# Norm and routing of the first image made inside the last head group of a convolution, attention and experts kernel

## The chip, the cores and the metric

The kernel runs on the eight cores of one Trainium2 chip. Each core computes two of the sixteen images and shares nothing with the others. The metric is the time of the slowest core in microseconds of device time: 1115.49 us is the median of three runs of the kernel before (1114.94 to 1116.01). Lower is better.

A core has five engines with a queue of instructions each: TensorE (PE; its weight loads are PEld), VectorE (DVE), ScalarE (ACT), GpSimd (POOL) and SyncE (SP), which here only issues DMAs. Each runs its own queue in order; they wait for each other by semaphores, which the program sets by hand (`wait_ge`, `then_inc`).

## The reference

Three blocks follow each other. Cut to what matters here:

```python
x = conv_block(x)                      # two binarised 3x3 convolutions, residual, clip
t = to_tokens(x)                       # (16, 1024, 64): 1024 tokens of 64 features per image
t = t + attention(_ln_t(t), ...)       # 4 attention sublayers, an FFN after the 2nd and the 4th
t = t + experts(_ln_t(t), ...)         # below
x = from_tokens(t)

def experts(x, Wg, bg, W1, b1, W2, b2):          # 8 experts, the best 2 per token
    top_w, top_i = top_k(x @ Wg + bg, 2)
    w = dense(softmax(top_w), top_i)             # (tokens, 8), two entries not zero
    return sum(w[:, e:e+1] * (gelu(x @ W1[e] + b1[e]) @ W2[e] + b2[e]) for e in range(8))
```

An attention sublayer has eight heads of 32 features and three branches for each token: attention to the means of blocks of 4 tokens, attention to its own block and the one best other block, and attention to itself and the token before; a sigmoid gate weighs the three. `_ln_t` is a plain layer norm. The part that this change moves is `_ln_t(t)` ahead of the experts and the routing (`top_k` and `softmax`), of the first of the core's two images only.

## The kernel before, in words

Three stages are three blocks of the program: `conv_phase`, `attention_phase`, `experts_phase`. A block begins when all engines have ended the one before.

**The attention stage** goes through 16 head groups, `gi` = 0 to 15 (`GIS`): 4 sublayers x 2 images x 2 groups of 4 heads. Groups 12 and 13 are the first image's last sublayer, 14 and 15 the second image's. A group has 12 steps (`UNITS`), one for each of its units: a unit is one head and 4 or 2 tiles of 128 tokens. The work on a unit runs over four steps, as a pipeline (`step`, `behind`). In step k TensorE makes the scores of unit k (L1093, L1095), VectorE their maximum (`unit_max`, L1322), and ScalarE splits the maximum in two parts. In the next step TensorE makes the transposed scores (`scores_t`, L1107 to L1114) and ScalarE the exponential and the marks of the best block; in the one after, TensorE makes the compressed output (L1144) and the first hit; in the third TensorE gathers the chosen keys and values (L1165), ScalarE copies the values (L839), VectorE multiplies the keys (L1335) and sums them to scores (L1342). TensorE's scores of step k+1 wait for the maximum of step k (`max_ready`), since both use one PSUM bank. So VectorE's order within a step matters: what stands ahead of `unit_max` puts off TensorE's next step.

**Beside it**, in steps 3 to 11, the softmax and the weighted values of the group before are made. `softmax_inputs`, `softmax_sums` and `softmax_weights` are VectorE's (steps 3, 4 and 5), the shares GpSimd's. Then come eight tiles of 128 tokens (`weighted_values`, `weigh_tile`): GpSimd multiplies values by weights in four products (L603, L600), adds pairs in the first four tiles (L802), and VectorE sums the terms (`weighted_sum`, L1431). Two buffers hold the products, so tile j waits for the sum of tile j-2. `SUMS` says which step sums which tile: tile 1 in step 7, 2 in 8, 3 in 9, 4 and 5 in 10, 6 and 7 in 11.

**Pieces.** Projections, output products, the FFN and the norms' transposes are pieces with a name, a step and one of two auxiliary PSUM banks, in the order in which `plan_pieces` lists them, by the step numbers in `STEPS` and its sisters. TensorE makes a piece at the end of its step, ScalarE and VectorE take it up at the start of the next (`at_step`). The plan of the period `TAIL` (16) is what comes after the last step: o0, o1 and y (output of group 14), then n0, n1 and r.

**The first image's way into the experts.** Its residual is complete after the piece Y in step 5 of group 15. `first_image_norm` has three parts: part 0 adds the tokens, which SyncE has loaded back from DRAM (L1403), and makes the mean (L86, L87); part 1 subtracts it and squares (L89, L92); part 2 sums up the variance (L94, L95). GpSimd makes the power -1/2 of the variance (`deviation(None)`, L100); `first_image_normed` multiplies (L105). The pieces n0 and n1 transpose the result (16 matmuls each, L78) and stack its high and low parts (ScalarE, then VectorE L1292). The piece r makes the logits of the router (16 matmuls, L1559), VectorE adds the bias (L1263). `route_picks` finds the best two (12 instructions and a subtraction, L1534 to L1541), ScalarE takes the exponential of the margin (`margin_exps`, L983), `route_weights` makes the weights (6 instructions, L1547 to L1552).

**The end of the stage before the change.** After step 11 of group 15 three more steps (12, 13, 14) drain the pipeline. On VectorE all three parts of the norm stand after step 12, the multiplication after step 13. After step 14: `softmax_inputs` of group 15, the pieces o0, o1, y, sums and weights of the softmax, the pieces n0 and n1, and then a loop over the eight tiles, in which GpSimd makes the products of tiles 0, 2, 4, 6 and VectorE sums them, and VectorE alone makes tiles 1, 3, 5, 7 (`weighted_tile`, L603, L600, L1422). Ahead of tile 1 stand the piece r and the picks (`PICKS_AT`), ahead of tile 3 the routing weights (`ROUTE_AT`). On GpSimd `low_expert_weights` (L815) and `deviation(None)` stand behind tile 7 of group 14. On SyncE `moe_weights` loads the first image's tokens after the last stack of queries and keys. The experts' stage then begins with `weights_to_rows` (L1941) on VectorE and its transposes (L1796) on TensorE.

## Time and profile before

| what | value |
|---|---|
| median of the runs | 1115.49 us |
| the profiled execution's own time | 1113.27 us |
| its span on the slowest core (core 0) | 1111.5 us |
| spans of the eight cores | 1105.4 to 1111.5 us |
| granted TensorE clock, mean of a core | 0.949 to 0.958 |
| PE busy | 995.4 us (90%) |
| DVE / ACT / POOL busy | 794.5 / 786.5 / 649.1 us (71%, 71%, 58%) |

All times of the rows are microseconds from the start of the span of core 0. A granted clock of 1.00 is 2.4 GHz, 0.50 is 1.2 GHz. The attention stage ends at 994 us, the experts' stage is the rest. A timeline row of several instructions (x16) gives the start of the first and the time that the group took together; in brackets stands how long the engine had been idle before it and who ended that. Busy shares are means over stages with different limits, and matmuls are pipelined, so that a busy PE is not one at its peak.

### The profile page before, as it was taken

What the parts mean: (1) busy time and instruction counts of PE and PEld (TensorE: products, weight loads), DVE (VectorE), ACT (ScalarE), POOL (GpSimd) and SP (SyncE); (2) the same over time, 40 slices, a digit from 0 to 9 for tenths busy, and PEclk for the clock granted to TensorE, in tenths of its full rate; (3) what the DMA queues carried; (4) which work ended last, traced back from release to release, by engine and by line L of the source; (5) the groups of instructions that cost most, each with busy time, mean ns of one, the idle gap of its engine ahead of it and who ended that gap; (6) DMA issues with size and microseconds to landing.
All of it is one profiled execution on the core that took longest, in us unless ns stands there. A gap on an engine that the chain in (4) does not pass through costs nothing. (4 is left out here: it accounts for less than half of the span.)

```text
span 1111.5 us, 22554 instructions; the slowest of 8 cores (1105.4 to 1111.5 us)
## 1 busy us (share of the span) xinstructions
PE 995.4 (90%) x7452; PEld 869.0 (78%) x7548; DVE 794.5 (71%) x1576; ACT 786.5 (71%) x2522; POOL 649.1 (58%) x801
## 2 busy tenths in 40 slices
PE   4499999999999999899998899999999999519998
PEld 3288889989898988788988889898989888515443
DVE  4444877787778678767786578777877777787754
ACT  3359787878887887587966788788778967314553
POOL 2242585968587768565957568767776867521000
PEclk9779999999999999899998999999999999759999
DMA  3132133204220432022200432132112320000000
GB/s 89 29 84 65 34 87 76 60 10 98 56 52 14 94 73 55 4 56 68 67 22 3 99 80 56 28 79 64 45 40 67 72 82 1 10 19 1 6 5 10
DMA packets 39490, 54.52 MB, mean 49 GB/s; under 512 B 11280, under 2 KB 29136, under 8 KB 39248
## 3 DMA queue, kind: packets, MB, share of 16 engines
q1 hardware_dynamic: 39216, 52.78, 19.9%
q8 instruction: 63, 1.03, 0.4%
q14 instruction: 51, 0.42, 0.1%
q10 hardware_dynamic: 160, 0.30, 0.1%
HBM read 5.85 MB, written 1.05 MB: 6 GB/s over the span
## 5 line engine op out<-in xcount | busy, mean ns | idle before, releaser
L1165 PE MATMUL bank<-kv_part,pick 128*128 128x256 f32 x1536 | 256.7, 303 | 6.4 <-DVE k_selected L1335 5.6
L1165 PEld LDWEIGHTS bank<-kv_part,pick 128*128 128x128 f32 x1536 | 209.6, 193 | 18.2 <-issue 7.7
L1144 PEld LDWEIGHTS bank<-v_block_mean,prob_t 128*128 128x128 f32 x1536 | 189.9, 193 | 8.3 <-issue 4.6
L1144 PE MATMUL bank<-v_block_mean,prob_t 128*128 128x34 f32 x1536 | 194.0, 272 | 2.6 <-ACT prob_t L929 2.3
L1431 DVE TENSOR_REDUCE o_tok<-v_prod 128x128 f32<-128x512 f32 (+2 forms) x124 | 116.9, 948 | 80.5 <-POOL v_prod L802 64.0
L603 POOL TENSOR_TENSOR v_prod<-v_sel,exps 128x512 f32<-128x512 f32 x124 | 130.6, 1054 | 42.0 <-DVE o_tok L1431 26.2
L1322 DVE TENSOR_REDUCE c_scores<-bank 128x2 f32<-128x512 f32 (+1 forms) x192 | 131.7, 686 | 23.0 <-PE bank L1095 18.1
L760 POOL TENSOR_TENSOR v_prod<-tok_queries,tok_keys 128x256 f32<-128x256 f32 (+1 forms) x64 | 100.0, 1574 | 82.3 <-DVE exps L1375 64.4
L1335 DVE TENSOR_TENSOR k_selected<-bank,tok_queries 128x256 f32<-128x256 f32 x256 | 104.2, 418 | 52.6 <-ACT v_sel L839 52.4
L839 ACT ACTIVATE v_sel<-bank 128x256 f32<-128x256 f32 x256 | 102.2, 399 | 49.7 <-PE bank L1165 48.0
L937 ACT ACTIVATE pick<-bank 128x512 fp32r<-128x512 f32 x192 | 118.6, 618 | 7.7 <-PE bank L1130 0.8
L914 ACT ACTIVATE max_part<-c_scores,max_part 128x1 fp32r<-128x1 f32 x512 | 116.2, 286 | 6.2
L929 ACT ACTIVATE prob_t<-bank 128x512 f32<-128x512 f32 x192 | 111.0, 578 | 4.0 <-PE bank L1114 2.2
L922 ACT ACTIVATE hot_t<-bank 128x512 bf16<-128x512 f32 x192 | 111.6, 581 | 0.0
L1114 PE MATMUL bank<-minus_identity,max_part 128*128 128x128 f32 (+1 forms) x512 | 111.2, 319 | 0.0
L1093 PE MATMUL bank<-k_stack,q_stack 128*128 128x128 f32 (+1 forms) x512 | 95.4, 289 | 15.5 <-DVE c_scores L1322 11.7
L1342 DVE TENSOR_REDUCE f_scores<-k_selected 128x8 f32<-128x256 f32 (+1 forms) x192 | 97.6, 508 | 6.3
L1093 PEld LDWEIGHTS bank<-k_stack,q_stack 128*128 128x128 f32 x512 | 79.4, 193 | 28.0 <-issue 14.1
L600 POOL TENSOR_TENSOR v_prod<-tok_values_gates,exps 128x128 f32<-128x128 f32 (+1 forms) x124 | 99.6, 803 | 0.0
L1107 PE MATMUL bank<-q_stack,k_stack 128*128 128x256 f32 (+1 forms) x320 | 94.9, 361 | 0.1
L1114 PE MATMUL bank<-identity_f32r,max_part 128*128 128x128 f32 (+1 forms) x512 | 91.3, 280 | 0.0
L839 ACT ACTIVATE max_part<-c_scores 128x2 fp32r<-128x2 f32 (+1 forms) x192 | 42.5, 221 | 67.5 <-DVE c_scores L1322 67.5
(283 smaller groups left out, 2241.3 us busy)
## 6 DMA issues: line engine op xcount, KB each, us to landing
q_stack<-q_parts SPq DMA_DIRECT2D x256, 128.0 KB, 2.3
k_stack<-k_part SPq DMA_DIRECT2D x256, 32.0 KB, 1.9
prev_keys<-tok_keys SPq DMA_DIRECT2D x32, 63.5 KB
prev_values<-tok_values_gates SPq DMA_DIRECT2D x32, 63.5 KB
w_in<-attn_w SPq DMA_DIRECT2D x4, 396.0 KB, 3.6
q_parts<-moe_w SPq DMA_DIRECT2D x1, 1024.0 KB, 5.1
conv_w_raw<-conv_w SPq DMA_DIRECT2D x2, 288.0 KB, 4.6
tokens_dram<-tokens SPq DMA_DIRECT2D x2, 256.0 KB, 2.1
```

The lines of the kernel that those rows point to most:

```text
L603: eng.tensor_tensor(vp[:, :, :, 0:BLK], v_sel[g][:, j].rearrange("p (h d) c -> p h d c", h=GH), fw[:, :, BLK:].unsqueeze(2).to_broadcast([ ...
L839: copy = lambda out, in_, **kw: nc.scalar.activation(out, in_, ACT.Copy, **kw)
L914: last = nc.scalar.activation(low[:, j, head:head + 1], c_sc[g][:, 0, j, head:head + 1], ACT.Identity, bias=high[:, j, head:head + 1].bitc ...
L922: nc.scalar.activation(hot_t[k % 2][:], ST[:, :], ACT.Relu, bias=1.0, scale=STEEP).then_inc(m["hot_ready"], 1)
L929: nc.scalar.activation(prob_t[k % 2][:], ST[:, :], ACT.Exp, scale=SCALE).then_inc(m["prob_ready"], 1)
L937: nc.scalar.activation(pick[k % 2][:], FI[:, :], ACT.Relu).then_inc(m["pick_ready"], 1)
L1093: mm(ps[:, i * nk * P:(i + 1) * nk * P], qs[:, head, tile_cols(j)], ks[:, head, 0:nk * P], start=i == 0, stop=False)
L1114: last = mm(by_half[:, :, i * P:(i + 1) * P], part[:, j, head:head + 1].to_broadcast([P, P]), ident[:].unsqueeze(1).to_broadcast([P, nk, P ...
L1144: last = mm(PV[:, i * VW:(i + 1) * VW], prob_t[k % 2][:, tile_cols(f * len(tiles) + i)], vc[g][:, f, head, :], start=f == 0, stop=f == nk - 1)
L1165: last = mm(GA[n % 2][:, t * 2 * GD:(t + 1) * 2 * GD], pick[k % 2][:, tile_cols(f * len(tiles) + j - tiles[0])], cols, start=f == 0 and a ...
L1322: v.tensor_reduce(top, sc, X_AXIS, ALU.max).then_inc(m["max_ready"], 1)
L1431: v.tensor_reduce(o_tok[:, j, :], v_terms[j % 2][:, :, terms], X_AXIS, ALU.add).then_inc(m["o_ready"], 1)
```

## The change

- The pieces n0 and n1 go to step 10 of group 15 and r to step 11 (`STEPS`, and the period `TAIL - 1` instead of `TAIL`).
- VectorE: part 0 of the norm after step 7 of group 15, parts 1 and 2 after step 8, the multiplication after step 9; the picks after step 12, the routing weights after step 14. The loop over the last eight tiles holds only the tiles.
- GpSimd: the power of the deviation stands ahead of tile 4 of group 14's weighted values, instead of behind `low_expert_weights`.
- ScalarE: the exponential of the margin stands between steps 13 and 14.
- SyncE: the first image's tokens are loaded ahead of the shift of group 14, not behind the last stack of group 15.

Instructions and their sizes stay the same.

```diff
--- before.py
+++ after.py
@@ -491,7 +491,7 @@
 
         SOURCES = {"r": ROUTED[0:2], "y": ["o0", "o1"], "U0": ["F0"], "U1": ["F1"], "Y": ["U0", "U1"], "k": NORMED}
         START, TAIL = -1, GIS
-        STEPS = {"o0": 0, "o1": 0, "y": 1, "F0": 3, "F1": 3, "U0": 4, "U1": 4, "Y": 5, "n0": 0, "n1": 0, "r": 0}
+        STEPS = {"o0": 0, "o1": 0, "y": 1, "F0": 3, "F1": 3, "U0": 4, "U1": 4, "Y": 5, "n0": 10, "n1": 10, "r": 11}
         STEPS_SAME_H = {"k": 2, "q0": 3, "q1": 4, "t0": 5, "t1": 6, "t2": 6, "t3": 7, "t4": 7, "t5": 8, "t6": 9, "t7": 10}
         STEPS_NEXT_H = {"h0": 5, "h1": 5, "k": 6, "q0": 7, "q1": 7, "t0": 8, "t1": 8, "t2": 9, "t3": 9, "t4": 10, "t5": 10, "t6": 11, "t7": 11}
         STEPS_AFTER_FFN = {"h0": 7, "h1": 7, "k": 8, "q0": 8, "q1": 9, "t0": 9, "t1": 10, "t2": 10, "t3": 11, "t4": 11, "t5": 12, "t6": 12, "t7": 12}
@@ -524,7 +524,7 @@
                 if nxt < GIS:
                     named += [(n, nxt) for n in (NORMED if nxt % GROUPS == 0 else []) + QK + TOKENS]
                     steps.update(STEPS_SAME_H if nxt % GROUPS else STEPS_AFTER_FFN if has_ffn(out) else STEPS_NEXT_H)
-                if period == TAIL:
+                if period == TAIL - 1:
                     named += [(n, GIS) for n in ROUTED]
                 made, plan[period] = {}, []
                 for name, gi in named:
@@ -661,8 +661,6 @@
 
                     for head in range(GH):
                         sp.wait_ge(m[f"qk_moved{head}"], GIS * 128 + 16)
-                    sp.wait_ge(m["w_split2"], LAYERS)
-                    load_tokens(0)
                     sp.dma_start(w1_in, io["moe_w1"]).then_inc(m["moe_w1_loaded"], 16)
                     sp.wait_ge(m["scored_t"], GIS * UNITS)
                     load_tokens(1)
@@ -671,6 +669,9 @@
                     sp.sem_inc(m[f"qk_moved{head}"], 16)
                 stack(0, False)
                 for gi in range(GIS):
+                    if gi == GIS - 2:
+                        sp.wait_ge(m["w_split2"], LAYERS)
+                        load_tokens(0)
                     shift(gi, gi % GROUPS)
                     if gi % PER_LAYER == PER_LAYER - GROUPS and gi + GROUPS < GIS:
                         layer(layer_of(gi) + 1)
@@ -788,6 +789,8 @@
                         if j <= 1 and has_ffn(gi - 1) and gi + 2 < GIS:
                             attention_deviation((gi - 1) // GROUPS + BATCH, [j])
                         r = j % BLK
+                        if j == PAIR_TILES and gi == GIS - 2:
+                            deviation(None)
                         if j >= 2:
                             pool.wait_ge(m["o_ready"], gi * TILES + j - 1)
                         last = weigh_tile(g_, gi, g, j)
@@ -829,7 +832,6 @@
                     if gi:
                         weighted_values(gi - 1, 1 - g, True)
                 low_expert_weights()
-                deviation(None)
                 pool.wait_ge(m["o_ready"], (GIS - 1) * TILES)
                 weighted_values(GIS - 1, (GIS - 1) % GROUPS, False)
 
@@ -1009,12 +1011,11 @@
                             expert_weights()
                 for k in range(UNITS, UNITS + 3):
                     step(GIS - 1, k)
-                for p in PLAN[TAIL][0:3]:
+                    if k == UNITS + 1:
+                        margin_exps()
+                for p in PLAN[TAIL]:
                     piece(p)
                 softmax_exps(GIS - 1, (GIS - 1) % GROUPS)
-                for p in PLAN[TAIL][3:]:
-                    piece(p)
-                margin_exps()
 
 
             @block.tensor
@@ -1343,9 +1344,9 @@
                                     k_sel[k % 2][:, 0:T, :].rearrange("p t (c d) -> p t c d", d=DH), X_AXIS, ALU.add).then_inc(m["k_sel_ready"], 1)
 
 
-                PICKS_AT, ROUTE_AT = 1, 3
-
-                NORM_AT, NORMED_AT = [UNITS] * 3, UNITS + 1
+                PICKS_AT, ROUTE_AT = UNITS, UNITS + 2
+
+                NORM_AT, NORMED_AT = [7, 8, 8], 9
                 SM_FIRST, SM_SECOND, SM_STEPS = 3, 6, 7
 
                 def softmax_inputs(gi, g):
@@ -1496,30 +1497,27 @@
                             layer(layer_of(gi) + 1)
                             if layer_of(gi) == FFN_EVERY:
                                 ffn_weights(1)
+                        if gi == GIS - 1:
+                            for part in range(3):
+                                if k == NORM_AT[part]:
+                                    first_image_norm(part)
+                            if k == NORMED_AT:
+                                first_image_normed()
+                route = Chain(dve, m["route_step"], 0)
                 for k in range(UNITS, UNITS + 3):
                     step(GIS - 1, k)
-                    for part in range(3):
-                        if k == NORM_AT[part]:
-                            first_image_norm(part)
-                    if k == NORMED_AT:
-                        first_image_normed()
+                    if k == PICKS_AT:
+                        route_picks(nc, route, st).then_inc(m["margin_ready"], 1)
+                    if k == ROUTE_AT:
+                        dve.wait_ge(m["ratio_ready"], 1)
+                        route_weights(nc, route, st, 0)
                 last, g = GIS - 1, (GIS - 1) % GROUPS
-                outputs, stacked, routed = PLAN[TAIL][0:3], PLAN[TAIL][3:5], PLAN[TAIL][5]
                 softmax_inputs(last, g)
-                for p in outputs:
+                for p in PLAN[TAIL]:
                     piece(p)
                 softmax_sums(last, g)
                 softmax_weights(last)
-                for p in stacked:
-                    piece(p)
-                route = Chain(dve, m["route_step"], 0)
                 for j in range(TILES):
-                    if j == PICKS_AT:
-                        piece(routed)
-                        route_picks(nc, route, st).then_inc(m["margin_ready"], 1)
-                    if j == ROUTE_AT:
-                        dve.wait_ge(m["ratio_ready"], 1)
-                        route_weights(nc, route, st, 0)
                     if j % 2 == 0:
                         weighted_sum(last, g, j, last * TILES + j // 2)
                     else:
```

## Rows read from the trace of the kernel before

**Rows 1.** The page: busy time, share of the span and instructions of the engines.

```profile
PE 995.4 (90%) x7452; PEld 869.0 (78%) x7548; DVE 794.5 (71%) x1576; ACT 786.5 (71%) x2522; POOL 649.1 (58%) x801
```

**Rows 2.** Waits, 928 to 996: engine and line, released by whom: total, times, longest.

```profile
PE bank L1796 <- DVE weights_to_rows L1941: 26.6, 1, 26.6
```

**Rows 3.** Windows: stretch, length, busy (x instructions) PE PEld DVE ACT POOL, PEclk, DMA.

```profile
906.00:908.00 2.00, 0.34 (x6) 0.38 (x8) 2.00 (x3) 1.01 (x3) 2.00 (x2) 1.00 0.09 26
908.00:910.00 2.00, 2.00 (x30) 1.89 (x26) 1.90 (x11) 0.69 (x1) 1.18 (x1) 0.70 0.10 26
910.00:912.00 2.00, 2.00 (x12) 1.69 (x9) 1.93 (x8) 0.69 (x1) 0.73 (x1) 0.50 0.93 291
```

**Rows 4.** Timeline, steps 7 to 10: start, length, engine, line, what [idle before <-releaser].

```profile
931.17 1.05 POOL L603 TENSOR_TENSOR v_prod<-v_sel,exps 128x512 f32<-128x512 f32 x1
931.25 0.69 DVE L1431 TENSOR_REDUCE o_tok<-v_prod 128x128 f32<-128x512 f32 x1 [0.99 <-POOL v_prod L802]
...
931.85 0.68 DVE L1322 TENSOR_REDUCE c_scores<-bank 128x2 f32<-128x512 f32 x1
...
932.80 0.56 PE L1093 MATMUL bank<-k_stack,q_stack 128*128 128x128 f32 x4
...
935.40 0.68 DVE L1322 TENSOR_REDUCE c_scores<-bank 128x4 f32<-128x512 f32 x1
...
936.52 0.40 PE L1093 MATMUL bank<-k_stack,q_stack 128*128 128x256 f32 x2
```

**Rows 5.** Timeline of the drain.

```profile
945.74 1.05 PE L1144 MATMUL bank<-v_block_mean,prob_t 128*128 128x34 f32 x8 [0.90 <-ACT prob_t L929]
...
947.15 4.56 POOL L815 TENSOR_TENSOR kv_part<-q_parts,kv_part 128x2048 fp32r<-128x2048 f32 x1
...
949.93 2.33 DVE L1403 TENSOR_TENSOR w_in<-w_in,x_residual 128x512 f32<-128x512 f32 x1
...
952.14 1.22 PE L1165 MATMUL bank<-kv_part,pick 128*128 128x256 f32 x8 [0.69 <-ACT pick L937]
...
955.40 0.17 DVE L95 TENSOR_SCALAR ln_var_attn<-ln_stat_attn 128x8 f32<-128x8 f32 x1
...
955.65 1.65 POOL L100 TENSOR_TENSOR ln_rstd_attn<-ln_var_attn,minus_half 128x8 f32<-128x8 f32 x1 [3.94 <-DVE ln_var_attn L95]
...
958.17 1.09 PE L78 MATMUL bank<-identity_f,h 128*64 128x128 f32 x16 [1.01 <-DVE h L105]
958.39 0.42 DVE L1342 TENSOR_REDUCE f_scores<-k_selected 128x8 f32<-128x256 f32 x1
```

**Rows 6.** Chain of waits, experts' stage: start, length, what.

```profile
1043.91 1.68 PE bank L1559 x16
```

**Rows 7.** Timeline of the tail.

```profile
969.92 0.69 DVE L1431 TENSOR_REDUCE o_tok<-v_prod 128x128 f32<-128x512 f32 x1 [4.57 <-POOL v_prod L802]
970.64 0.22 DVE L1263 TENSOR_TENSOR w_in<-bank,router_weights_biases 128x64 f32<-128x64 f32 x1
970.69 1.05 POOL L603 TENSOR_TENSOR v_prod<-v_sel,exps 128x512 f32<-128x512 f32 x1 [0.80 <-DVE o_tok L1431]
...
975.75 0.68 DVE L603 TENSOR_TENSOR v_prod<-v_sel,exps 128x512 f32<-128x512 f32 x1
...
978.22 0.68 DVE L1431 TENSOR_REDUCE o_tok<-v_prod 128x128 f32<-128x512 f32 x1
...
981.31 0.69 DVE L603 TENSOR_TENSOR v_prod<-v_sel,exps 128x512 f32<-128x512 f32 x1
...
984.52 1.08 DVE L1431 TENSOR_REDUCE o_tok<-v_prod 128x128 f32<-128x896 f32 x1
985.51 0.68 DVE L603 TENSOR_TENSOR v_prod<-v_sel,exps 128x512 f32<-128x512 f32 x1
...
989.44 1.21 DVE L1431 TENSOR_REDUCE o_tok<-v_prod 128x128 f32<-128x1024 f32 x1
...
992.50 1.35 DVE L1422 TENSOR_REDUCE o_tok<-v_prod 128x128 f32<-128x1152 f32 x1
```

## The prediction

> **What bounds the kernel now.** I read the page first: TensorE is busy for 90% of the span [rows 1], so inside the head groups work is worth something only if it lets TensorE go on sooner. The view of waits of the end of the attention stage then shows the one long hole: TensorE waits 26.6 us for VectorE's `weights_to_rows`, the first instruction of the experts' stage [rows 2]. That stage cannot begin before VectorE has summed the eighth tile of the last head group, so what counts is when VectorE ends at 993.85 (992.50 + 1.35) [rows 7]. The timeline splits the way there in three.
>
> Steps 7 to 11 of the last group (928 to 944): GpSimd makes a tile of products in some 3.5 us and VectorE sums it; VectorE's `unit_max` of a step (L1322) releases TensorE's scores of the next (L1093). The maxima begin at 931.85 and 935.40, the next scores at 932.80 and 936.52 [rows 4]: 0.95 and 1.12 us, of which the maximum takes 0.68. TensorE waits little or nothing; it has about 0.3 to 0.4 us in hand.
>
> The drain (944 to 959): TensorE's last gather (L1165) ends at 953.36, but VectorE, which has the first image's norm in front of it (949.93 to 955.57), takes its last scores at 958.39 to 958.81 [rows 5]. The softmax starts there.
>
> The tail (970 to 994): the sum of tile 0 waits 4.57 us for GpSimd and ends at 970.61. From there VectorE is full: logits and picks up to 975.75, tile 1, the sum of tile 2 (978.22), routing weights up to 981.31, tile 3, and so on [rows 7].
>
> **The change part by part.** Three things leave the end. (a) Logits and picks (L1263 to L1541), 975.75 - 970.64 = 5.1 us, and the weights (L1547 to L1552), 981.31 - 978.90 = 2.4 us: 7.5 us of the tail [rows 7]. (b) The norm in the drain: 955.57 - 949.93 = 5.6 us, then the wait for GpSimd's power (1.65 us) and one more 0.69 [rows 5]. (c) The stacking of n0 and n1 after the softmax. It lies under VectorE's 4.57 us wait for GpSimd [rows 7] and gives nothing.
>
> All of it comes back earlier. Undisturbed, the picks are 13 and the weights 6 short instructions. One like them is L1263, 0.22 us [rows 7]; I take 0.25 from start to start, since each waits for the semaphore of the one before: 3.3 and 1.5 us. The rest of the 7.5 us was waiting beside GpSimd's tiles.
>
> *Norm in steps 7 and 8.* In step 7 VectorE ends tile 1's sum at 931.94; the addition of the tokens (L1403) has two SBUF inputs, and GpSimd is in a product from 931.17 to 932.22 [rows 4]. In the drain the same addition took 2.33 us and ended 0.55 after GpSimd's 4.56 us subtraction (947.15 to 951.71), where a 128x512 product alone takes 0.68 [rows 5, 7]. So here it ends at about 932.8, the mean at 933.75: the maximum of step 8 begins 1.9 us late, TensorE's step 9 at 934.5, **1.7 late**. Step 8: maximum, products, scores and sum to about 936.0 (tile 2 has been waiting, so part of the delay is swallowed), then two products, a reduction and a short one: 3 x 0.69 + 0.17 and the gaps, 2.4 us without waiting, 3.6 if both two-input instructions meet a GpSimd product of 1.05 us half done. The maximum of step 9 begins at 938.4 to 939.6 against 935.40, and TensorE's step 10 at 939.1 to 940.3 instead of 936.52: it had itself been put off by 1.7, so it stands another **0.9 to 2.1**.
>
> *GpSimd's power at tile 4.* In its queue tiles 4 to 7 and the subtraction L815 stand behind it. It waits for the variance (938.4 to 939.6), while tile 3 is done at 939.1 to 939.9: at most half a microsecond of wait, and 1.65 us of work. The tiles come 2 us late; so does VectorE, and nothing waits for L815, which ends near 955.
>
> *TensorE.* n0 and n1 in step 10: 2 x 1.09 = 2.2 us [rows 5]; the vector they need is ready at 942 to 943.2, TensorE gets there at 943 to 944.2, so no stall, with 1 us in hand. While they run the maximum of step 10 is made, so VectorE's delay costs nothing more. r in step 11: 1.7 us at full clock, the price of the second image's 16 [rows 6]. A wait of 0.90 us for the probabilities (L1144 at 945.74) falls in with it [rows 5]. Sum at the last gather: 1.7 + (0.9 to 2.1) + 2.2 + 1.7 - 0.9 = 5.6 to 6.8 us later, it ends at 959.0 to 960.2. On ScalarE the exponential of the margins stands before the last copy of selected values; the picks run on VectorE from about 956.0 to 959.3, so it is just not late. Then 1.4 us of copy, product and score (the two of VectorE 0.42 each [rows 5]), 1.5 us of weights with nothing beside them: the softmax starts at 961.9 to 963.1 against 958.88. **The drain ends 3.0 to 4.2 us later**; I take 3.6.
>
> *SyncE.* The load of the first image's tokens moves from behind the last stack of queries and keys to ahead of the shift of group 14: one issue more in a queue that waits there for the token copies, one less in front of `moe_w1`. L1403 began in the drain without waiting for it [rows 5] and now begins 18 us earlier, the load more than a whole group earlier. I take zero; if the load were late, it would show as a wait at L1403 in step 7, and VectorE would stand there.
>
> *Tail.* The 7.5 us are not all gained, since GpSimd's tile 2 (970.69 on) had run under the picks. It takes 3.6 us alone. Tile 5 on VectorE beside tile 6 on GpSimd took 3.9 us (985.51 to 989.44) where tile 1, of the same shape, alone took 2.5 (975.75 to 978.22) [rows 7]; I add 0.9 to GpSimd's tile for it, as tile 1 will now run beside tile 2. The sum of tile 2 then starts 4.5 us after tile 0's sum, against 7.6: 3.1 won. From that sum to tile 4's it was 984.52 - 978.22 = 6.3; without the weights 3.9, with tile 3 now beside GpSimd's tile 4 another 1.4: 5.3, 1.0 won. After it nothing changes. **Won: 4.1 us**; 4.9 if tile 3 and 4 meet less, 3.4 if tile 2 comes later still.
>
> One rule speaks to this: the Trainium skill, SBUF — State Buffer, "Who interferes with whom", has it that a VectorE instruction with two SBUF inputs and a GpSimd instruction reading SBUF exclude each other, whoever comes first holding the port to its end. The trace agrees (2.33 us for 0.68). Taken strictly, it puts the norm at the upper of my two ends and the whole change near +0.1 instead of -0.5.
>
> **Sum:** +3.6 - 4.1 = **-0.5 us**. The profiled execution has 1111.5 us of span and 1113.27 in all; the median is 1115.49, 2.2 above. 1113.27 - 0.5 = 1112.8, and on the median 1115.0. From 0.2% (2.2 us) on I call it a difference, about what a measurement of this kernel can tell.
>
> **Rivals.**
> *B, the norm fits into VectorE's gaps and TensorE never stands.* Then the last gather comes only 2.2 + 1.7 - 0.9 = 3.0 later, at 956.4, the softmax at 956.4 + 1.4 + 1.5 = 959.3, 0.4 later than before; 0.4 - 4.1 = -3.7, 1111.8 us. For it: VectorE waits 0.99 us for tile 1 in step 7 [rows 4] and for every tile up to 3. Against it: these waits lie before the sum, and the norm parts stand behind it, right ahead of the next maximum.
> *C, TensorE's clock falls in the group.* At 906 to 908 it stood for want of a norm (0.34 us busy of 2), and then had a granted clock of 0.70 and 0.50, that is 1.2 GHz, for some 3 us [rows 3]: 0.3 x 2 + 0.5 x 2 = 1.6 us lost. Its two new stalls, before steps 9 and 10, are 3.8 us together in the upper case, though a full step lies between them. With the drain at +4.2, the clock 1.6 and a tail that wins only 3.4, the sum is +2.4: 1117.9 us, slower. It decides from a single stall of about 2.3 us, as long as the one seen.
> *D, the picks or the vector for n0 come too late.* If GpSimd's power slips by more than the 1 us in hand, TensorE waits at n0, and every further microsecond goes to the end: +1.5 at 2 us more, 1117.0. The norm would then not be hidden at all, only moved.
>
> **Chances.** Forecast 0.50, B 0.27, C 0.18, D 0.05. The forecast's own range is 1112.9 to 1117.1 (its ends: 3.0 - 4.9 = -1.9, and 4.2 - 3.4 = +0.8, each with 0.8 more for gaps between instructions that I did not add up). To leave out no more than 2 in 10 the range goes to B's price and past C's: 1111.7 to 1118.2. Faster by over 0.2%: nearly all of B, a little of the forecast, 0.29. Slower by over 0.2%: two thirds of C, a little of D and of the forecast, 0.18. Same: 0.53.
>
> **What would show it.** In the timeline of the changed kernel: `unit_max` of steps 8 and 9 late by 1.9 and 3 to 4 us against step 7's; TensorE idle for 1.7 and 0.9 to 2.1 us before L1093 of steps 9 and 10 (B: under 0.5); L1403, L89 and L92 between 0.7 and 1.8 us each; L78 and L1559 in steps 10 and 11 at granted clock 1.00 (C: 0.5); from the start of tile 1's sum (931.25) to the softmax's start (958.88) 31.2 us instead of 27.6; from the end of tile 0's sum to the end of tile 7's 19.1 us instead of 23.2. It is wrong if these last two do not nearly cancel.

## The result: 0.3% slower, and the profile after

The changed kernel takes 1118.61 us (median; 1115.70 to 1119.89 over 9 runs), the kernel before 1114.94 (1112.42 to 1116.12 over 9 runs on the same chip). The ratio is 1.003, 95% interval 1.0016 to 1.0043. The forecast was 1115.0, its range ended at 1118.2: the time lies just outside, on the side that had a chance of 0.18. Ratios and intervals leave out the executions in which the four cores of one die ran some per cent longer at a lower clock (up to two in some of the experiments below).

The profiled execution took 1116.94 us with a span of 1115.2 on core 1, against 1111.5 before. The page's first part and the waits of TensorE (TensorE's line waited for: total, times, longest) answer [rows 1] and [rows 2]:

```profile
PE 1005.8 (90%) x7548; PEld 875.5 (79%) x7548; DVE 796.7 (71%) x1576; ACT 789.3 (71%) x2522; POOL 652.7 (59%) x801
...
PE bank L1794 <- DVE weights_to_rows L1939: 31.0, 1, 31.0
PE bank L1094 <- DVE c_scores L1323: 2.4, 2, 1.8
```

The share of busy time says nothing: 90% as before. TensorE leaves the attention stage earlier (31.0 us of waiting instead of 26.6), and there is a wait of 1.8 us for the maxima that was not there.

**The steps 7 to 10**, in the timeline of core 1 (start, length, engine, line, what, idle before it and its releaser), to be held against [rows 4]; 1 is added to most line numbers:

```profile
933.99 0.69 DVE L1432 TENSOR_REDUCE o_tok<-v_prod 128x128 f32<-128x512 f32 x1 [0.99 <-POOL v_prod L805]
934.59 0.92 DVE L1404 TENSOR_TENSOR w_in<-w_in,x_residual 128x512 f32<-128x512 f32 x1
...
936.65 0.69 DVE L1323 TENSOR_REDUCE c_scores<-bank 128x2 f32<-128x512 f32 x1
...
937.49 0.63 PE L1094 MATMUL bank<-k_stack,q_stack 128*128 128x128 f32 x4 [1.77 <-DVE c_scores L1323]
...
938.64 0.85 DVE L89 TENSOR_TENSOR ln_centred_attn<-w_in,ln_mean_attn 128x512 f32<-128x512 f32 x1
...
939.53 1.45 DVE L92 SCALAR_TENSOR_TENSOR ln_normed_attn<-ln_centred_attn 128x512 f32<-128x512 f32 x1
...
941.73 0.91 DVE L95 TENSOR_SCALAR ln_var_attn<-ln_stat_attn 128x8 f32<-128x8 f32 x1
...
942.56 0.68 DVE L1323 TENSOR_REDUCE c_scores<-bank 128x4 f32<-128x512 f32 x1
```

The first norm piece stands between tile 1's sum and the next maximum; TensorE waits 1.77 us for it. Before step 10 no wait of TensorE is shown, although the maximum comes late once more. The windows of the same core say why (stretch, length, busy of PE, PEld, DVE, ACT, POOL, then PEclk and DMA):

```profile
934.00:936.00 2.00, 1.72 (x15) 1.44 (x14) 1.97 (x3) 1.10 (x3) 2.00 (x2) 1.00 0.00 0
936.00:938.00 2.00, 0.51 (x5) 0.54 (x6) 1.90 (x5) 0.59 (x3) 1.92 (x4) 1.00 0.00 0
938.00:940.00 2.00, 2.00 (x14) 1.90 (x12) 1.97 (x4) 1.34 (x4) 2.00 (x2) 0.70 0.00 0
940.00:942.00 2.00, 2.00 (x10) 1.73 (x10) 1.93 (x3) 0.82 (x2) 1.92 (x3) 0.50 0.00 0
```

Behind the wait the granted clock falls to 0.50, that is 1.2 GHz, and TensorE, slower now, no longer reaches step 10 ahead of VectorE. In the kernel before no core shows a low clock in these steps; in the changed one all 8 do between steps 7 and 11.

**The tail**, to be held against [rows 7]. Tile 0's sum and the eighth tile's:

```profile
976.13 0.69 DVE L1432 TENSOR_REDUCE o_tok<-v_prod 128x128 f32<-128x512 f32 x1 [5.90 <-POOL v_prod L805]
...
993.96 1.35 DVE L1423 TENSOR_REDUCE o_tok<-v_prod 128x128 f32<-128x1152 f32 x1
```

From the end of tile 0's sum to the end of tile 7's: 993.96 + 1.35 - 976.82 = 18.5 us, where before it is 993.85 - 970.61 = 23.2.

**The experts' stage**, where nothing was changed. TensorE's timeline of core 1 of the changed kernel:

```profile
1054.09 0.50 PE L1805 MATMUL bank<-h_stack,kv_part 128*128 128x512 f32 x1 [1.20 <-ACT moe_units L1731]
1054.43 0.40 PE L1806 MATMUL bank<-h_stack,kv_part 128*128 128x512 f32 x1
1054.75 1.92 PE L1824 MATMUL bank<-moe_units,expert_w 128*64 128x512 f32 x4
1056.46 1.91 PE L1794 MATMUL bank<-identity_f,weights_to_rows 128*64 128x128 f32 x8
```

and the same wait in the kernel before, core 0, with the windows around each (after, then before):

```profile
1052.13 0.50 PE L1807 MATMUL bank<-h_stack,kv_part 128*128 128x512 f32 x1 [1.20 <-ACT moe_units L1733]
```

```profile
1054.00:1056.00 2.00, 1.91 (x6) 0.77 (x7) 1.96 (x5) 1.30 (x3) 0.00 (x0) 0.71 0.00 0
1056.00:1058.00 2.00, 2.00 (x10) 1.51 (x7) 0.27 (x1) 0.00 (x0) 0.00 (x0) 0.50 0.00 0
```

```profile
1052.00:1054.00 2.00, 1.87 (x9) 0.93 (x10) 1.93 (x6) 1.34 (x3) 0.00 (x0) 1.00 0.00 0
1054.00:1056.00 2.00, 2.00 (x12) 1.36 (x10) 0.31 (x1) 1.15 (x2) 0.00 (x0) 1.00 0.00 0
```

The wait of 1.20 us for ScalarE is the same in both. In the changed kernel the clock is at 0.50 behind it; before, it stays at 1.00.

**Where the time went.** I cut each core's timeline at five marks of VectorE: the inputs of the softmax in group 14 and in group 15, the start of tile 1's sum in step 7, the start of the last softmax, and the end of the attention stage (taken at the start of the first experts' instruction, L1869). Means over the 8 cores, in us; "falls" counts the cores whose clock falls between 58.1 and 59.3 us after the start of the experts' stage:

```
kernel                     group 14  sum 1 to  to end of  experts'  falls  sum of
                           to 15     softmax   attention  stage            1, 3, 4
                           (1)       (2)       (3)        (4)
before                     53.43     27.6      62.93      117.05    0      233.4
after                      54.32     31.0*     62.71      118.82    6      235.9
```

*on five cores; 31.9, 34.0 and 36.4 on three. Column 2 is a part of column 3; from the softmax to the end of tile 0's sum it is 11.7 us in both, from there to the end of the stage (the tail) 23.55 and 18.81. The stretch between the second mark and tile 1's sum, which no column holds, is the same in both. The three sections change by +0.9, -0.2 and +1.8, together +2.4 us before rounding, and the start of group 14 lay 0.9 later in this execution, which I put down to chance (the mean is 852.1 to 855.1 over all the runs below, most of them alike up to there). That is the 3.3 us by which the mean span grew, from 1107.8 to 1111.1, and 0.3% of the time.

### The profile page after: what moved, and what is told of

It reads as the page before. It is cut to its first block and busy times, and to the rows that moved or that the text cites. A ratio compares the mean times of both kernels' runs of the same rounds, so it can differ in the third digit from the quotient of the medians.

```text
span 1115.2 us, 22651 instructions; the slowest of 8 cores (1104.8 to 1115.2 us)
## 1 busy us (share of the span) xinstructions
PE 1005.8 (90%) x7548; PEld 875.5 (79%) x7548; DVE 796.7 (71%) x1576; ACT 789.3 (71%) x2522; POOL 652.7 (59%) x801
## 3 DMA queue, kind: packets, MB, share of 16 engines
HBM read 5.85 MB, written 1.05 MB: 6 GB/s over the span
## 5 line engine op out<-in xcount | busy, mean ns | idle before, releaser
L1166 PE MATMUL bank<-kv_part,pick 128*128 128x256 f32 x1536 | 261.8, 308 | 5.4 <-DVE k_selected L1336 4.7
L1166 PEld LDWEIGHTS bank<-kv_part,pick 128*128 128x128 f32 x1536 | 214.8, 198 | 17.1 <-issue 7.2
```

The source lines that it names most:

```text
L1166: last = mm(GA[n % 2][:, t * 2 * GD:(t + 1) * 2 * GD], pick[k % 2][:, tile_cols(f * len(tiles) + j - tiles[0])], cols, start=f == 0 and a ...
```

## The experiments

All runs are compared with the kernel before on the same chip. The spans of single executions differ by 2 to 3 us with the start of group 14, so the sections are what tells kernels apart; within one kernel they repeat to 0.1 us on cores whose clock did the same.

### e1 and e2: the tokens' load, alone and taken back

e1 is the kernel before with the load moved; e2 the changed kernel with the load at its old place.

```diff
# e1, in before.py
-                    sp.wait_ge(m["w_split2"], LAYERS)
-                    load_tokens(0)
                     sp.dma_start(w1_in, io["moe_w1"]).then_inc(m["moe_w1_loaded"], 16)
...
+                    if gi == GIS - 2:
+                        sp.wait_ge(m["w_split2"], LAYERS)
+                        load_tokens(0)
                     shift(gi, gi % GROUPS)
# e2: the same in reverse, in after.py
```

> The kernel before with the one edit that the first image's tokens are loaded ahead of the shift of group 14. Theory (the load is no free move): from the softmax inputs of group 14 to those of group 15, 53.4 us on all eight cores of the kernel before and 53.8 to 55.2 us in the changed one, becomes 53.8 us or more, up to 55.2 on cores whose granted clock falls in group 14; everything from tile 1's sum of group 15 on stays as before (62.9 us to the end of the stage); the median is 0.5 to 1.5 us up. Rival (the load costs nothing, as I had predicted, and the later group 14 to 15 is chance): 53.4 us on all cores, the same time.

> The changed kernel with the token load put back behind the last stack. Theory (the load is no free move): 53.4 us between the softmax inputs of groups 14 and 15 on all cores, the rest as in the changed kernel (61.5 us from tile 1's sum to the end of the stage on cores without a second fall of the clock), 0.5 to 1.5 us faster than the changed kernel. Rival (the load is needed there): the addition of the tokens in step 7 waits for the load; or no change in either number.

Measured: e1 has a ratio of 1.0017 (1.0005 to 1.0028); section (1) is 54.10 in the mean, though not longer on all cores as expected, and all else as before. e2 has 53.45 in section (1), as before, and keeps the rest of the changed kernel: 31.0 on seven cores, stage 118.81 with six falls; ratio 1.0016 (1.0000 to 1.0032). SyncE's queue in e1, core 3, shows the price (SPq is the engine's own queue; L658 is the tokens' load, L652 the first copy of the shift):

```profile
843.81 0.58 SPq L642 DMA_DIRECT2D q_stack<-q_parts  x1
844.43 1.32 SPq L658 DMA_DIRECT2D w_in<-tokens_dram  x1
845.85 2.01 SPq L652 DMA_DIRECT2D prev_keys<-tok_keys  x2
```

One issue more, 1.42 us from start to start, ahead of the copies of keys and values on which group 14 waits. The waits of e1 from 853 to 910 us on core 0 show who stands for them:

```profile
POOL v_prod L761 <- DMA prev_values<-tok_values_gates: 1.4, 1, 1.4
```

GpSimd waits for the shift's copies, 1.0 to 2.2 us on each of the eight cores of e1 and of the changed kernel, and on no core of the kernel before or of e2. In e1 two cores lose nothing by it and four 0.4 to 0.5 us; on cores 3 and 6 the clock is low for 3.4 us in group 14 besides, and they lose 1.7.

### e3 and e4: only the moment at which the experts' stage begins

Two reductions of VectorE (1.2 us together) in the tail, whose results nobody reads: in the changed kernel (e3) and in the kernel before (e4). One profiled execution each.

```diff
+                for out in (ln.stat, ln.mean):
+                    v.tensor_reduce(out[:], ln.hn[:], X_AXIS, ALU.add)
```

> The changed kernel with two reductions of 0.69 us more on VectorE behind the last tile, so that the experts' stage starts 1.3 us later against the group's clock changes. Theory (moment): the fall of the granted clock 57 to 59 us into the experts' stage, seen on 6 of 8 cores of the changed kernel and on none of the kernel before, hangs on the moment at which the stage starts, which the change moved by 1.4 us; it vanishes on most cores, the stage takes 117.0 instead of 119.3 us there, and the kernel is not slower for the delay. Rival (something in the stage differs after the change, or chance): 6 of 8 or so still fall, and the time is 1.3 us up.

> The kernel before with the same two reductions behind the last tile. Theory (moment): the start of the experts' stage moves by 1.3 us to moments where the clock falls 57 to 59 us in, at least on part of the cores, so a stage of 119.3 us where it was 117.0, 1.3 + 2.2 us up on those. Rival: no core falls, only 1.3 us up.

Measured: with e3 none of 8 cores falls and the stage takes 116.98 us (after: 118.82 and six). With e4 four cores fall; they take 119.3 to 119.6, the other four 116.6 to 116.9. The same instructions with the same wait of 1.20 us take some 2.5 us more or not by when they begin: 1.2 us later was enough to bring the fall into the kernel before and to take it out of the changed one. Single executions could differ by chance, but the other kernels without extra matmuls in this stage agree: e2 and e5 fall again, on six and seven cores. An earlier low stretch, at a wait of some 2.3 us for VectorE that every core has, tells the cores apart: they fall at 58 us where it starts 17.1 us or more after the stage's start, or at 14.8 or 14.9 and then lasts 6.8 us, and don't where it starts at 15.1 to 17.1 and lasts 3.4 (17.1 occurs on both sides).

### e5: without the norm

e2 without VectorE's norm and its multiplication, whose semaphores are raised at once; n0, n1 and r run on whatever lies in their inputs. One profiled execution.

```diff
                         if gi == GIS - 1:
-                            for part in range(3):
-                                if k == NORM_AT[part]:
-                                    first_image_norm(part)
-                            if k == NORMED_AT:
-                                first_image_normed()
+                            if k == NORM_AT[2]:
+                                dve.sem_inc(m["var_ready"], 1)
+                            if k == NORMED_AT:
+                                dve.sem_inc(m["moe_normed"], 1)
```

> The changed kernel with the token load put back late and without VectorE's part of the first image's norm (L1404, L86, L87, L89, L92, L94, L95, L105 are left out, so the first image's routing works on stale values; the power, n0, n1, r, picks and weights stay). Theory (stall and clock): TensorE no longer stands before steps 9 and 10, the granted clock does not fall in the group after tile 1's sum (changed kernel: a fall 3.5 to 4.5 us after it on 7 of 8 cores), and from tile 1's sum to the softmax it takes 28.0 to 29.0 us instead of 31.0: what is left over 27.6 minus the norm's place in the drain is the matmuls of n0, n1 and r. Rival (VectorE's drain sets the end: picks and weights, whatever the norm does): 30 to 31 us with or without it.

Measured: 30.5 us on seven cores and 29.04 on one, hardly less than the 31.0 with the norm. The first stall and its fall are gone, but TensorE now waits at r, and the clock is low from 17.2 to 18.6 us after tile 1's sum on, for 6.8 us on the seven and 3.4 on the one:

```profile
943.46 1.92 PE L1555 MATMUL bank<-router_w_part,h_stack 128*128 128x8 f32 x16 [1.10 <-DVE h_stack L1292]
```

I had not expected that. The two values give the price of a low clock at this place, 1.45 us for each 3.4. An estimate from it is 27.6 us with no low clock, as in the kernel before; no core ran so. It is a net figure: n0, n1, r, the picks and the weights come in and the norm's 5.6 us of VectorE in the drain go out. What is measured is that moving n0, n1 and r into the group costs 1.4 to 2.9 us by the clock even where no norm stands there.

### e6, e7 and e8: the norm elsewhere, and the delay again

e6 (from e2) puts the norm's pieces in steps 6 to 10 right ahead of each step's tile sum, where VectorE waits for GpSimd anyway, n0 and n1 in step 11, r in step 12. e7 is e6 with the routing weights behind `softmax_weights`, under the wait for GpSimd's tile 0. e8 is e2 with e3's delay.

```diff
# e6, from e2
-        STEPS = {"o0": 0, "o1": 0, "y": 1, "F0": 3, "F1": 3, "U0": 4, "U1": 4, "Y": 5, "n0": 10, "n1": 10, "r": 11}
+        STEPS = {"o0": 0, "o1": 0, "y": 1, "F0": 3, "F1": 3, "U0": 4, "U1": 4, "Y": 5, "n0": 11, "n1": 11, "r": 12}
...
+                    if gi == GIS - 1:
+                        first_image_norm(k)
                     if gi and k in SUMS:
...
-                PICKS_AT, ROUTE_AT = UNITS, UNITS + 2
+                PICKS_AT, ROUTE_AT = UNITS + 1, UNITS + 2
# e7, from e6
-                    if k == ROUTE_AT:
-                        dve.wait_ge(m["ratio_ready"], 1)
-                        route_weights(nc, route, st, 0)
...
+                dve.wait_ge(m["ratio_ready"], 1)
+                route_weights(nc, route, st, 0)
```

> The changed kernel with the token load late, the norm cut into five parts (tokens and mean in step 6, subtraction in 7, square in 8, variance in 9, multiplication in 10), each ahead of that step's tile sum, where VectorE waits for GpSimd anyway (2.25, 0.99, 1.48, 1.14 us), n0 and n1 in step 11, r in 12, picks after 13. Theory (place, not work, costs): no fall of the clock in the group on most cores, 26.3 to 28 us from tile 1's sum to the softmax (changed kernel 31.0), 18.8 in the tail, 57 to 59 us in all against 61.5 and 62.9. The experts' stage 117.0 us if its first fall of the clock comes 15.2 to 17.0 us in, 119.2 if at 17.1 or later. 3 to 6 us faster than the kernel before, by how the clock falls. Rival (the same work costs the same anywhere in the group): 31 us to the softmax, no gain.

> As in_waits, with the six instructions of the routing weights behind softmax_weights, where VectorE waits 5.9 us for GpSimd's tile 0. Theory (the weights stand bare in the drain): the softmax 1.4 us earlier; GpSimd loses up to 0.9 us beside them, so 0.5 to 1.4 us less from tile 1's sum to the end than in_waits. Rival: GpSimd's shares are held up as much as was won; equal.

> The changed kernel with the token load late and two reductions more on VectorE behind the last tile (1.2 us), so two of the three costs are taken away: no fall of the clock 57 to 59 us into the experts' stage. Theory (the account is complete): 53.4 us between the softmax inputs of groups 14 and 15, 62.7 us from tile 1's sum to the end (but 3 to 5 more on a core with a second fall in the group), 117.0 us of stage; the same time as the kernel before within 0.15%, 2 to 3 us below the changed kernel though it does more work. Rival (something else made it slower): still 0.3% above.

Measured: e6 1.0031 (1.0016 to 1.0046), e7 1.0019 (1.0002 to 1.0035), e8 1.0026 (1.0010 to 1.0042): in time all three missed. In e6 the early stall is gone, and r waits instead, core 1:

```profile
950.44 1.05 PE L1143 MATMUL bank<-v_block_mean,prob_t 128*128 128x34 f32 x8 [1.13 <-ACT prob_t L930]
...
954.91 1.92 PE L1557 MATMUL bank<-router_w_part,h_stack 128*128 128x8 f32 x16 [1.77 <-DVE h_stack L1291]
```

The clock falls at +23 and on five cores stays low into the experts' stage; sum 1 to softmax takes 32.4 to 33.1, and on those five the softmax itself 1.5 more. In e7 it is the same on four cores; its softmax begins 1.4 us earlier in the mean, but the tail begins and the stage ends only 0.4 us earlier, since GpSimd's tile 0 takes 1.0 us longer to come: nearer to the rival's account. In e8 the sections came out as expected, with no falls in the experts' stage (117.19), but three of 8 cores have a second low stretch in the group, with 34.0 us there, and the time is set by the slowest core: it did not come down to that of the kernel before.

### e9 to e13: TensorE kept at work where it waits

So far the stall and the fall of the clock had come together. These kernels keep TensorE at work and leave VectorE as late as it was: extra matmuls of 512 columns, into a PSUM bank that nobody reads at that time, stand ahead of the matmul that waits. VectorE's work and its order are those of e2. e9: five ahead of the scores of step 9. e10: four in the experts' stage, ahead of the wait for ScalarE. e11: both. e12: e11 and five ahead of step 10. e13: e12 and three ahead of r.

```diff
# e9 (e12: k in (9, 10))
+                    if gi == GIS - 1 and k == 9:
+                        p = at_step(gi, STEPS["n0"])[0]
+                        pe.wait_ge(m[f"aux_free{p.bank}"], p.n + 1)
+                        for i in range(5):
+                            mm(AX[p.bank][:, 0:CHUNK], ks[:, 2, tile_cols(i % 2)], qs[:, 2, 0:CHUNK], start=True, stop=True)
                     if k < UNITS:
                         scores(gi, gi % GROUPS, k)
# e10
+                        if k == 1 and u == SECOND_TRANSPOSE_AT:
+                            pe.wait_ge(m["img_ready"], k + HALVES)
+                            for i in range(4):
+                                mm(FIN_PS[:, :], w1[0][:, i, 0:P], stacks[b][:, 0:CHUNK], start=True, stop=True)
                         first_layer(u, U0 + u, k)
```

> The changed kernel with the tokens loaded late again (e2), and five extra matmuls (q stack against key stack, 512 columns, some 0.3 us each, into a PSUM bank that is free and that nobody reads) put on TensorE ahead of the scores of step 9 of the last group, where it waits 1.80 us for VectorE in e2. Nothing waits for them. The time at which VectorE frees the scores' bank is the same. Theory (the first norm piece costs mostly through the clock, which falls as TensorE comes back from that wait): on cores where e2 showed the 6.8 us of low clock from +3.5 to +4.5 us after tile 1's sum, it is gone or starts at the second place (+17 to +23), and where it is gone tile 1's sum to softmax takes 28.5 to 29.7 us for e2's 31.0; mean over the cores at least 1 us under e2's. Rival (the fall is set by something else that lies at that moment, as the run without VectorE's norm, which kept a fall, suggests): the fall stays at +4 and 31.0 stays, within 0.2 us. Time against before: theory 0.998 to 1.001, rival 1.002. The experts' stage is expected to vary with the moment at which it starts: 116.9 or 119.4 per core.

> The changed kernel with the tokens loaded late again (e2), and four extra matmuls (512 columns, some 0.3 us each, into the bank of the final products, after its reader is done and before the transposes of the weights write it) on TensorE where it waits 1.19 us for ScalarE's table loads in the experts' stage. Theory (the fall of the clock at +58 to +59 us of the stage answers that wait, on the cores that reach it at a certain time): the 3.4 us of low clock there is on none of the 8 cores and the stage takes 116.9 to 117.5 us on each (e2: 119.0 to 119.4 on 6 of 8). Group unchanged: 31.0. Mean span 1.8 us under e2's 1111.2, time against before 0.999 to 1.001 (e2: 1.0016). Rival (the fall at +59 comes by the hour whatever TensorE does there, or is only moved): some 6 of 8 cores keep a fall of 3.4 us at +58 to +62, stage 119.

> Both fillings together (e9 and e10). If both theories hold: tile 1's sum to softmax 28.5 to 29.7 us on most cores, experts' stage 116.9 to 117.5, and the time 0.996 to 0.999 of before, the first version here that is faster than it. If the clock's fall in the group only moves to the second place: 30 to 31 us and 0.999 to 1.001. If neither holds, as e2: 1.0016.

e10 is clean: no fall on any of 8 cores, though on seven the earlier low stretch starts 17.3 to 18.0 us into the stage, where without the extra matmuls every core fell; stage 117.35 to 117.78 (mean 117.65) where e2 had 118.81; ratio 1.0001 (0.9990 to 1.0013). Core 3, TensorE's wait and a window behind it:

```profile
1047.44 0.50 PE L1804 MATMUL bank<-h_stack,kv_part 128*128 128x512 f32 x1 [0.27 <-ACT moe_units L1730]
```

```profile
1048.00:1050.00 2.00, 2.00 (x14) 1.15 (x13) 1.62 (x4) 0.69 (x1) 0.00 (x0) 1.00 0.00 0
```

e9 went as neither theory had it. The fall at +4 us is gone on every core, and another comes at +10 to +11, 6.8 us long on three cores and 10.2 on five: sum 1 to softmax takes 33.7 to 35.3, and the ratio is 1.0019 (1.0004 to 1.0034). e11 repeats it (1.0020, 35.0 to 35.3). Core 1 of e9:

```profile
933.12 0.63 PE L1093 MATMUL bank<-k_stack,q_stack 128*128 128x128 f32 x4 [0.68 <-DVE c_scores L1327]
...
938.92 0.50 PE L1093 MATMUL bank<-k_stack,q_stack 128*128 128x256 f32 x2 [1.89 <-DVE c_scores L1327]
```

```profile
938.00:940.00 2.00, 1.08 (x8) 1.04 (x9) 1.97 (x5) 1.07 (x6) 1.90 (x3) 1.00 0.00 0
940.00:942.00 2.00, 1.91 (x12) 1.73 (x10) 2.00 (x4) 2.00 (x3) 2.00 (x3) 0.66 0.03 8
942.00:944.00 2.00, 2.00 (x9) 1.33 (x8) 1.08 (x4) 1.94 (x6) 2.00 (x4) 0.50 0.00 0
```

With the clock full, TensorE reaches step 10 early and waits 1.89 us there. This is the forecast's second stall (0.9 to 2.1); in the changed kernel the low clock of the first had covered it on seven cores; core 4, whose clock did not fall behind the first stall of 1.79 us, waits 1.89 us here as well and falls then. Its fall comes when there is more for TensorE to do, and costs more than the one it replaces.

> As e11 (late token load, four extra matmuls in the experts' stage, five ahead of the scores of step 9), and five more ahead of the scores of step 10, where e9 shows TensorE waiting 1.89 us for VectorE and the clock low for 6.8 or 10.2 us from 1.5 us behind it. Theory (each of the norm's two stalls is enough for a fall, and the second had been covered by the clock that was low already): no fall at +3 to +12 us after tile 1's sum on any core; tile 1's sum to softmax 28.5 to 29.7 us where none comes later, mean under 30.5; experts' stage 117 on all cores; time 0.997 to 0.9995 of before. Rival (a fall comes in this stretch whatever is filled, as with the run without the norm, whose fall came at +17 to +18): a fall at +12 to +23 on most cores, 30.5 to 35 us, time 1.000 to 1.002.

> As e12, and three extra matmuls ahead of the router's logits in step 11, where the run without the norm showed TensorE waiting 1.10 us for VectorE and a fall behind it. If the fall moves from stall to stall, this one takes the last of the group's long waits away: none of 6.8 us on most cores between tile 1's sum and softmax, 28.5 to 29.7 us, time 0.997 to 0.9995. If e12 shows no fall there already, the three cost 0 to 0.5 us and nothing else changes. Rival (the fall isn't bound to TensorE's waits): 30.5 us and more, with a fall at +12 to +28 on most cores.

e12 has no fall at +3 to +12. On three cores there is none in the whole stretch, and they give what no run before had shown: VectorE's norm in the group with TensorE's clock full takes **30.5 us** from sum 1 to softmax (30.51 to 30.54). TensorE still waits 0.7 us for VectorE behind either batch of extra matmuls, so they delay nothing there. Two cores with 3.4 us of low clock at +22 take 32.0, three with 6.8 us at +21 take 33.6: 1.5 us for each 3.4 again, and the later fall that the rival had named, on five of eight cores. Core 3 of e12, in windows of 4 us:

```profile
930.00:934.00 4.00, 3.34 (x23) 2.72 (x22) 3.86 (x8) 1.93 (x6) 3.92 (x5) 1.00 0.00 0
934.00:938.00 4.00, 3.26 (x23) 2.50 (x20) 3.93 (x6) 1.51 (x5) 3.82 (x4) 1.00 0.02 4
938.00:942.00 4.00, 3.92 (x32) 3.37 (x33) 3.08 (x6) 4.00 (x10) 4.00 (x6) 1.00 0.00 0
```

e13 has no fall on any core, and 31.2 us on all: its three extra matmuls ahead of r cost 0.7 themselves. Both ratios are 1.0001 (0.9982 to 1.0020 and 0.9987 to 1.0014). Neither reached my 0.997 to 0.9995. My 28.5 to 29.7 us for a full clock was wrong by 0.8 us and more: most of the 3.4 us that the drain had grown by is VectorE's norm, not the clock.

### e14 and e15: the low clock that the tail leaves behind

In all kernels TensorE stands 26 to 31 us in the tail and its clock is low then and for the first microseconds of the experts' stage. e14 is e12, e15 the kernel before, each with bursts of extra matmuls released by the sums of the tail's tiles (e14 has 24 more right behind the last maximum), and four ahead of the first transposes of the stage.

```diff
+                pe.wait_ge(m["max_ready"], GIS * UNITS)
+                fill(24)                                         # e15: 0
+                for j, n in enumerate([12, 3, 13, 3, 12, 3, 9]):  # e15: 20, 3, 14, 3, 11, 3, 9
+                    pe.wait_ge(m["o_ready"], (GIS - 1) * TILES + j + 1)
+                    fill(n)
```

> As e12, and TensorE kept at work in the tail: some 90 extra matmuls of 512 columns (into a bank that nobody reads), in bursts released by the sums of tiles 0 to 6, and four in the experts' block ahead of its first transposes. In e12 and before TensorE stands 26 to 31 us there, and its clock is low (1.2 GHz) from then until 5 to 8 us into the experts' stage. Theory (the low clock at the start of the experts' stage is the price of that wait, the same mechanism as in the group): the clock is full at the first transposes (8 in 1.04 us instead of 1.97), and the stage takes 2 to 3.5 us less, 114 to 115.5; time 0.9965 to 0.999 of before. Rival 1 (work of no use costs as much clock elsewhere): stretches of low clock appear in the tail or the stage that were not there, and the stage stays at 117 or more. Rival 2 (the first microseconds of the stage wait for ScalarE and VectorE, not for TensorE): clock full, stage at most 1 us shorter.

> The kernel before with TensorE kept at work in its tail in the same way (63 extra matmuls after the sums of tiles 0 to 6, four in the experts' block). It tells whether what e14 gains has anything to do with the change. Theory: the stage 114 to 115.5 us for 117.05, time 0.997 to 0.999 of before, everything up to the tail's end unchanged (27.6, 11.7, 23.6 us). Rivals as for e14.

Measured: **e14 has a ratio of 0.9980 (0.9971 to 0.9990)**, the one version here whose interval lies below the kernel before. Its stage takes 115.15 to 115.25 us on all 8 cores. The first transposes of the stage, core 1, which take 1.97 us in the kernel before, and the windows of core 0 of e14 and then of the kernel before at that point:

```profile
994.35 1.09 PE L1809 MATMUL bank<-identity_f,weights_to_rows 128*64 128x128 f32 x8
```

```profile
996.00:998.00 2.00, 2.00 (x16) 1.79 (x16) 0.69 (x1) 0.92 (x2) 0.00 (x0) 1.00 0.02 4
```

```profile
996.00:998.00 2.00, 2.00 (x10) 1.67 (x10) 0.00 (x0) 0.23 (x1) 0.00 (x0) 0.50 0.52 209
```

16 instructions in the 2 us instead of 10. The gain of the stage doesn't depend on the change: in e15 it is 113.7 us on six cores, 3.3 less than before. But two cores of e15 show two low stretches more in the stage (at +1.9 and +15.5 us) and take 116.7; the slowest core sets the time, and it is 0.9997 (0.9979 to 1.0014). There my expectation of 0.997 to 0.999 missed. The sections of e14 and e15 add up to the same 231.1 us and their intervals overlap: what e14 gains is the filling of the tail, and that the moved norm adds anything to it is not shown.

All runs on one scale (columns as in the table above):

```
kernel                      (1)      (2), typical     (3)     (4)     falls  1+3+4   ratio
before                     53.43    27.6             62.93   117.05   0     233.4
after                      54.32    31.0             62.71   118.82   6     235.9   1.003
e1  load alone             54.10    27.6             62.90   116.91   0     233.9   1.0017
e2  load taken back        53.45    31.0             61.89   118.81   6     234.2   1.0016
e3  after + delay          54.02    31.0             63.75   116.98   0     234.8
e4  before + delay         53.45    27.6             64.07   118.09   4     235.6
e5  e2 without norm        53.44    30.5             60.85   119.18   7     233.5
e6  norm in the waits      53.44    32.4 to 33.1     64.25   116.94   0     234.6   1.0031
e7  and weights later      53.44    30.9 to 31.9     63.85   116.98   0     234.3   1.0019
e8  e2 + delay             53.44    31.0, 3 at 34.0  63.81   117.19   0     234.4   1.0026
e9  fill at step 9         53.44    33.7 to 35.3     65.27   117.22   1     235.9   1.0019
e10 fill in experts        53.44    31.0, 3 at 34.0  62.65   117.65   0     233.7   1.0001
e11 e9 and e10             53.44    35.0 to 35.3     65.61   117.18   0     236.2   1.0020
e12 e11, fill at step 10   53.45    30.5, 5 more     62.58   117.38   0     233.4   1.0001
e13 e12, fill at r         53.46    31.2             61.75   117.60   0     232.8   1.0001
e14 e12, fill in the tail  53.44    30.5, 3 at 33.6  62.47   115.21   0     231.1   0.9980
e15 before, fill in tail   53.45    27.6             63.13   114.48   0     231.1   0.9997
```

## Why the prediction was wrong, step by step

**What held.** The first stall: 1.7 us forecast, 1.77 on core 1. The second: 0.9 to 2.1 forecast, 1.89 where a full clock lets it be seen (e9). The drain, 27.6 to 31.2 us: 31.0 on the typical core, and 30.5 with the clock full throughout (e12), so the +2.9 without the clock lies just under the forecast's 3.0 to 4.2. The tail: 4.1 us forecast, 4.74 on every core, within the 3.4 to 4.9. TensorE did not wait at n0 nor VectorE at L1404, and ScalarE's wait of 0.91 us for the picks ended before the copy behind it could start: rival D did not happen. Rival B did not either: even e5, where the norm makes TensorE wait nowhere, takes 29.0 to 30.5 us for B's 28.0 (27.6 + 0.4), since the clock falls behind the wait for r. On a typical core the attention stage's end is 61.5 us after tile 1's sum, 1.4 less than before, where the forecast had 0.5 less.

**SyncE: "I take zero; if the load were late, it would show as a wait at L1403".** This step failed. The load wasn't late, what stands behind it was: one issue of 1.42 us in front of the shift's copies, for which GpSimd then waits. It costs 0.7 us in the mean and 1.7 on the cores whose clock falls there (e1), and e2 takes it away. I had named the queue and looked only at who waits for the load.

**Rival C, "It decides from a single stall of about 2.3 us".** With it the forecast put the price of a low clock in the group at nothing, and this step failed too. The threshold was taken from the one stall that the trace of before showed [rows 3]. The clock fell behind stalls of 1.77 and 1.89 us in the group and of 1.20 in the experts' stage, on all 8 cores in the group: on seven 3.5 to 5.1 us after tile 1's sum, on one at 9.9, behind the second stall as in e9. C's chance of 0.18 was far too low. Its price was also mis-sized, in both directions. Directly behind the first stall, 6.8 us of low clock cost only 31.0 - 30.5 = 0.5, because TensorE would have waited for VectorE there anyway (e9's 1.89 us); from +17 us on, where TensorE has a backlog and the timeline of the slower cores shows it waiting for nobody, the same cost 3.0. C's 1.6 is neither. Three of the eight cores drew the dear kind, and the slowest core sets the time. That C's 1117.9 us lies near the measured 1118.61 is luck: its sum has no load and no experts' stage in it, and a tail that wins 3.4 where it won 4.7.

**The sum, which ended at the end of the attention stage.** The forecast added nothing for the experts' stage, since none of its instructions was touched. That is the largest miss: +1.8 us in the mean, +2.0 to +2.5 on six cores. e3 and e4 show that it hangs on when the stage starts, e10 that it is the clock's fall behind the wait of 1.20 us. The change moved the start by 1.4 us against the group, and 1.2 us was enough to turn it round in either kernel. The 0.3 to 0.6 us that remain in e10 and e13 over the kernel before (117.65 and 117.60 to 117.05) go with the low clock at the stage's beginning: it ends 6.6 to 7.8 us after the start in e10 and e13 (one core 4.7), 5.4 to 6.8 before. That was not tested by itself.

Together: -0.2 in the attention stage's end (the gain of 1.4 on typical cores less what three cores lost), +0.9 for the load, +1.8 in the experts' stage.

**The SBUF rule** put the norm at the forecast's upper end, and on VectorE that is where it lay. Beside GpSimd's product of 1.05 us the addition took 0.92 us, not the 2.33 of the drain [rows 5]; in both it ends 0.55 us after GpSimd's instruction. In step 8 the norm's part took 3.9 us (938.64 to 942.56) for a forecast of 2.4 to 3.6, since the short L95, priced at 0.17, took 0.91. With a full clock TensorE's step 10 then starts 9.4 us after tile 1's sum (e9, e12), where the forecast's range ended at 9.05. That the drain came out below its range nevertheless lies with the term for n0, n1 and r, 2.2 + 1.7 - 0.9 = 3.0 us: from step 10's scores to the end of the last gather e12 takes only 1.6 us more than the kernel before, and TensorE's waits of 0.90 and 0.68 us there are both gone, of which the forecast had counted the first. The Trainium skill, SBUF — State Buffer, "Who interferes with whom", counts tensor_scalar, where it can use both ports in a fast mode, among the instructions that can meet GpSimd; the trace agrees in L95, 0.91 us in the group against 0.17 in the drain for the same 128x8.

**What stays open.** Why three cores of the changed kernel, and five of e12, get a low stretch some 21 to 27 us after tile 1's sum, behind no wait that the timeline shows, while others with the same instructions don't, I can't say; it differs from core to core in one execution. Two things bear on it: in the kernels that leave n0, n1 and r in the tail (before, e1, e4, e15) no core has one ahead of the tail's own, and in e13, with three extra matmuls ahead of r, none of the eight has. That is one execution of e13, and the mechanism is not shown. That the moment of the stage's start decides about the fall at +58 us is shown; what it is measured against was not.

## What to carry to other kernels

When a change inserts work into a stretch that an engine runs through at full clock, price two things apart: the wait itself, and a low clock behind it, whose cost depends on whether TensorE has a backlog then (0.5 us against 3.0 for the same 6.8 us). A change that only moves the start of a later stage can slow that stage by 2% with every instruction and wait in it unchanged, so look at its waits of 1 us and more even if it isn't touched, and where such a wait can't be removed, useless matmuls in it can be cheap (e10), and in a long idle tail they shorten the stage behind it by 2.2 to 3.3 us (e14, e15); but one filled stall can hand the fall on to the next (e9), and where there is no wait they cost their own time (e13, 0.7 us). For a transfer moved forward in a queue, ask what stands behind it, not only who waits for it.

## What the hardware showed that was not expected

- A wait of TensorE of 1.20 us was followed by 3.4 us at 1.2 GHz on six cores of the changed kernel and on none before; starting 1.2 us later changed it in both kernels (e3: 0 of 8, e4: 4 of 8).
- Filling a stall can cost: with the first of two stalls filled, the second brought a low stretch of 6.8 to 10.2 us, and the stretch took 33.7 to 35.3 us instead of 31.0 (e9).
- The clock left low by TensorE's wait in the tail costs the experts' stage 3.3 us (117.0 to 113.7 in e15); 67 useless matmuls win it back on six of its eight cores (in e14, with 83, the stage is 2.2 us shorter than in e12) and delay VectorE's and GpSimd's tail by 0.2 to 0.3 us (18.8 to 19.1, 23.55 to 23.75). That matmuls keep the clock up is in line with the Trainium skill, TensorE: Matmul & The Clock Gate, "Loop structure matters more than you think", which wants them back to back; the runs here agree (1.00 in e14 where the kernel before has 0.50).
